# Another order of the head step in a two-block cross-attention and feed-forward kernel

### What does this kernel compute?

```python
def _L1_xattn_ref(hidden_states, encoder_hidden_states, Wq, Wk, Wv, Wo, gq, gk):
    ...
    q = (hidden_states @ Wq).reshape(B, Sq, H, D)
    k = (encoder_hidden_states @ Wk).reshape(B, Skv, H, D)
    v = (encoder_hidden_states @ Wv).reshape(B, Skv, H, D)
    q = rmsnorm(q, gq)
    k = rmsnorm(k, gk)
    scores = jnp.einsum('bqhd,bkhd->bhqk', q, k) * scale
    attn = jax.nn.softmax(scores, axis=-1)
    out = jnp.einsum('bhqk,bkhd->bqhd', attn, v)
    out = out.reshape(B, Sq, H * D)
    return out @ Wo
...
    x = x + jnp.tanh(g_xattn[0]) * _L0_xattn_ref(_layernorm(x, axis=-1), ctx_1024, L0_xattn_Wq, L0_xattn_bq, L0_xattn_Wk, L0_xattn_bk)
    x = x + jnp.tanh(g_ffn[0]) * _L0_ffn_ref(_layernorm(x, axis=-1), L0_ffn_gate_weight, L0_ffn_gate_up_proj, L0_ffn_down_proj)
    x = x + jnp.tanh(g_xattn[1]) * _L1_xattn_ref(_layernorm(x, axis=-1), ctx_1024, L1_xattn_Wq, L1_xattn_Wk, L1_xattn_Wv, L1_xattn_Wo, L1_xattn_gq, L1_xattn_gk)
    x = x + jnp.tanh(g_ffn[1]) * _L1_ffn_ref(_layernorm(x, axis=-1), L1_ffn_gate_w, L1_ffn_up_w, L1_ffn_down_w, L1_ffn_gate_s, L1_ffn_up_s, L1_ffn_down_s)
```

### What was edited?

Every engine gets another order within the head step. On TensorE step N is now: scores of N, queries of N + 1, pieces to turn, output of N - 3, context of N - 2, turned probabilities of N - 1, turned squares of N + 1. The context thus runs one step later than before, and so does the output. VectorE begins the step with the second reciprocal of N - 1, the low part of the output of N - 3 and the sum of the squares; the low parts of the probabilities of N - 2 stand between the two maxima. ScalarE begins with the high parts of the probabilities of N - 2. GpSimd normalises the probabilities of N - 1 at the start of the step, then raises the query sums to the power -0.5, then makes the low parts; the two instructions for the keys' low part become one, and one wait of the second normalisation goes. The context moves from bank 6 to bank 3, the turned pieces from bank 3 to bank 6, and the feed-forward block uses other banks. After the last head the output, context and probabilities that are left stand between parts of the first two gate and up products. The region `R` (working tiles of all blocks after the constants) begins at an address with the same remainder modulo 512 as `lnat`, 192 bytes further.

```diff
         zeros = place("zeros", [P, 512], BF16)
-        R = top[0]
+        R = top[0] + (lnat - top[0]) % 512
         def context_bank(N):
 
-            return bank[6]
+            return bank[3]
...
             if k in (0, 2 * FFT + 1):
-                return (2, 3)
-            return (4, 5) if k % 2 else (6, 7)
+                return (2, 4)
+            return (5, 3) if k % 2 else (6, 7)
...
             def softmax_norm(N, par, b):
 
                 pool.wait_ge(s_recip, 2 * N + b + 1)
-                if b == 1 and not (isinstance(N, int) and N == LAST):
-                    pool.wait_ge(s_bias, 2 * N + 3)
                 pm = Pm[par][:, b]
                 nc.gpsimd.tensor_tensor(pm, pm, prec[par][:, b, :].unsqueeze(2).broadcast_to([P, 2, SEQ]),
                                         ALU.mult).then_inc(s_norm, 1)
...
-                for b in range(2):
-                    ins = nc.gpsimd.tensor_tensor(lo[:, :, b], turned[:, :, b], hi[:, :, b], ALU.subtract)
-                    if b == 1:
-                        ins.then_inc(k_lo, 1)
+                nc.gpsimd.tensor_tensor(lo, turned, hi, ALU.subtract).then_inc(k_lo, 1)
 
             def head_pool(n, h, par, at):
 
                 N = n + h * HEADS
-                softmax_norm(N, par, 0)
+                if at != 0:
+                    softmax_norm(N - 1, 1 - par, 0)
+                    softmax_norm(N - 1, 1 - par, 1)
+                query_scale(N, par)
                 if at + 2 <= LAST:
+                    query_weights_low(N + 2)
                     keys_low(N + 2)
-                    query_weights_low(N + 2)
-                if at != LAST:
-                    query_scale(N + 1, 1 - par)
-                softmax_norm(N, par, 1)
+                if at == LAST:
+                    softmax_norm(N, par, 0)
+                    softmax_norm(N, par, 1)
...
             query_weights_low(1)
-            query_scale(0, 0)
             keys_low(1)
             all_heads(head_pool)
...
 
                 N = n + h * HEADS
-                if at not in (0, 1):
+                if at >= 2:
+                    probs_high(N - 2, 0)
+                    probs_high(N - 2, 1)
+                softmax_exp(N, par, 0, at in (0, 1))
+                if n in TURN:
+                    xt_high(h + 3, (6, 6), 1 - h, (TURN[n],))
+                if at == LAST:
                     out_high(N - 2)
-                softmax_exp(N, par, 0, at in (0, 1))
-                if at == LAST:
-                    softmax_exp(N, par, 1, False)
-                if at != LAST:
+                else:
                     query_high(N + 1)
                 if at == 0:
                     head_product_high(7)
-                else:
-                    probs_high(N - 1, 0)
-                    probs_high(N - 1, 1)
-                if at == HEADS + 1:
+                if at == HEADS + 2:
                     s.wait_ge(head_out, HEADS)
                     block_end(2, 0, tg[:, 2:3])
-                if at != LAST:
-                    softmax_exp(N, par, 1, at in (0, 1))
-                if n in TURN:
-                    xt_high(h + 3, (3, 3), 1 - h, (TURN[n],))
+                softmax_exp(N, par, 1, at in (0, 1))
+                if 2 <= at < LAST:
+                    out_high(N - 2)
 
             query_high(0)
             head_product_high(6)
             all_heads(head_act)
+            for b in range(2):
+                probs_high(LAST - 1, b)
             act_(table_out[:], ones[:], ACT.Silu).then_inc(silu_table, 1)
...
             ff_act(0, 0)
             out_high(LAST - 1)
-            ff_high(0, 0)
             for b in range(2):
                 probs_high(LAST, b)
+            ff_high(0, 0)
+            out_high(LAST)
             ff_act(0, 1)
-            ff_high(0, 1)
-            out_high(LAST)
             s.wait_ge(head_out, 2 * HEADS)
             block_end(3, 0, tg[:, 2:3])
+            ff_high(0, 1)
             for k in range(2, 2 * (FFT + 1)):
                 ff_act(k // (FFT + 1), k % (FFT + 1))
                 ff_high(k // (FFT + 1), k % (FFT + 1))
-                if k == 4:
+                if k == 3:
                     xt_high(5, (0, 1), 1)
...
 
                 N = n + h * HEADS
+                if at >= 1:
+                    softmax_recip(N - 1, 1 - par, 1)
+                if at >= 3:
+                    out_low(N - 3)
+                query_squares(N)
+                if at >= 2:
+                    probs_low(N - 2, 0)
                 softmax_bias(N, par, 0)
-                if at not in (0, 1):
-                    out_low(N - 2)
+                if at >= 2:
+                    probs_low(N - 2, 1)
+                k = h + 1
+                if n in BACK:
+                    residual(k, BACK[n], 6)
                 softmax_bias(N, par, 1)
+                if n in TURN:
+                    xt_low(k + 2, (6, 6), k % 2, (TURN[n],))
                 if at + 2 <= LAST:
                     query_weights_high(N + 2, 16 * (N + 3))
-                softmax_recip(N, par, 0)
-                if at + 2 <= LAST:
                     keys_high(N + 2)
                 if at != LAST:
                     query_low(N + 1)
                 if at == 0:
                     head_product_low(7)
-                else:
-                    probs_low(N - 1, 0)
-                    probs_low(N - 1, 1)
-                if at == HEADS + 1:
+                if at == HEADS + 2:
                     v.wait_ge(head_out, HEADS)
                     block_end(2, 1, tg[:, 2:3])
-                if at != LAST:
-                    query_squares(N + 1)
-                softmax_recip(N, par, 1)
...
                     V.tensor_copy(wfhi[:, WFT - 1, :], wff[:, WFT - 1, :]).then_inc(ff_hi, 1)
                     V.tensor_copy(wfhi[FFR:2 * FFR, WFT, :], wff[FFR:2 * FFR, WFT, :]).then_inc(ff_hi, 1)
-                k = h + 1
-                if n in BACK:
-                    residual(k, BACK[n], 3)
                 if n in STATS:
                     new_stats(k, STATS[n])
                 if n in APPLY:
                     ln_apply(8 + 2 * k + APPLY[n], (k % 2) * HTILES + 2 * APPLY[n])
-                if n in TURN:
-                    xt_low(k + 2, (3, 3), k % 2, (TURN[n],))
...
                 V.tensor_tensor(fhidlo[i % 2][r, :], fhid[i % 2][r, :], f32(fhidhi[i % 2][r, :]), ALU.subtract).then_inc(f_lo, 1)
 
-            ff_hidden(0, 0)
+            out_low(LAST - 2)
+            softmax_recip(LAST, LAST % 2, 1)
+            for b in range(2):
+                probs_low(LAST - 1, b)
             out_low(LAST - 1)
-            ff_low(0, 0)
             for b in range(2):
                 probs_low(LAST, b)
-            ff_hidden(0, 1)
-            ff_low(0, 1)
+            ff_hidden(0, 0)
+            ff_low(0, 0)
             out_low(LAST)
             v.wait_ge(head_out, 2 * HEADS)
             block_end(3, 1, tg[:, 2:3])
+            ff_hidden(0, 1)
+            residual(3, 0, 0)
+            new_stats(3, 0)
+            ff_low(0, 1)
+            residual(3, 1, 1)
+            new_stats(3, 1)
             for k in range(2, 2 * (FFT + 1)):
                 ff_hidden(k // (FFT + 1), k % (FFT + 1))
                 if k == FFT + 1:
                     v.wait_ge(f_down, FFT + 1)
                     for i in range(2):
                         xb = x[:, 2 * i:2 * i + 2, :].rearrange("p a b -> p (a b)")
-                        V.tensor_tensor(xb, bank[2 + i][:], xb, ALU.add).then_inc(x_new, 1)
-                if k == 2:
-                    residual(3, 0, 0)
-                    new_stats(3, 0)
+                        V.tensor_tensor(xb, bank[2 + 2 * i][:], xb, ALU.add).then_inc(x_new, 1)
                 ff_low(k // (FFT + 1), k % (FFT + 1))
                 if k == 2:
-                    residual(3, 1, 1)
-                    new_stats(3, 1)
+                    ln_half(5)
                 if k == 3:
-                    ln_half(5)
-                if k == 4:
                     xt_low(5, (0, 1), 1)
...
                 for b in range(2):
                     pe.wait_ge(s_norm, 2 * N + b + 1)
-                    if b == 0 and not (isinstance(N, int) and N == 0):
-                        pe.wait_ge(ctxo_lo, N)
                     if not (isinstance(N, int) and N == 0):
                         pe.wait_ge(p_lo, 2 * N - 1 + b)
                     for j in range(2):
 
             def weighted_context(N, H):
 
+                pe.wait_ge(ctxo_lo, N)
                 for b in range(2):
...
-            def ff_gate_up(H, i):
+            def ff_gate_up(H, i, parts=(0, 1)):
                 k = H * (FFT + 1) + i
                 G, U = gate_up_banks(k)
                 if 3 <= k < 2 * FFT + 1:
                     pe.wait_ge(f_h, k - 1)
                 c = tile_cols(H, HALF)
-                for j in range(2 if i < FFT else 1):
+                for j in parts if i < FFT else (0,):
...
                 scores(N)
                 if n == HEADS - 1 and h == 0:
```

(78 more changed lines are left out.)

### Where does the old version spend its time?

One profiled execution on the slowest core, in us unless ns is written; L12 is line 12 of the kernel. 1 busy time (PEld: TensorE's weight loads), 2 busy tenths in 40 slices (PEclk: granted clock), 3 DMA queues, 4 the chain that ended last, 5 costly groups with the idle time before them and its releaser, 6 DMA issues.

```text
span 572.1 us, 9331 instructions
## 1 busy us (share of the span) xinstructions
PE 553.7 (97%) x3013; PEld 457.7 (80%) x3013; DVE 437.4 (76%) x865; ACT 338.9 (59%) x919; POOL 342.7 (60%) x375
## 2 busy tenths in 40 slices
PE   8999999999999999997799999999999999999997
PEld 4778888888878888875688888887888887788886
DVE  3866777787678777857777788889899999964743
ACT  4878665656545655434666666666767655674332
POOL 4440667678666767304777777778788888830100
PEclk9999999999999999997899999999999999999999
DMA  7700464646456564300011111100000000000011
GB/s 248 288 1 10 115 173 132 177 157 169 137 141 191 163 181 160 120 9 11 19 56 48 47 46 47 33 21 10 19 19 21 18 19 20 10 1 1 1 38 37
DMA packets 38855, 44.55 MB, mean 78 GB/s; under 512 B 4668, under 2 KB 29948, under 8 KB 38556
## 3 DMA queue, kind: packets, MB, share of 16 engines
q1 hardware_dynamic: 38364, 44.02, 25.3%
q10 hardware_dynamic: 448, 0.01, 0.0%
HBM read 34.45 MB, written 9.57 MB: 77 GB/s over the span
## 4 chain that ended last, share of the span: by engine, by line
PE 60%; DVE 18%; DMA 7%; ACT 7%; issue 4%; SPq 2%; POOL 1%; DVEq 0%; ACTq 0%
PE bank L283 17%; PE bank L285 16%; PE bank L284 16%; DMA turned<-kblk 6%; PE bank L1442 3%; DVE act L991 3%; PE bank L1416 3%; DVE smax L1078 2%; SPq L388 2%; DVE hidlo L999 2%; DVE hid L995 2%; DVE qlo L1067 2%; DVE olo L1096 1%; ACT whi L699 1%; DVE PTlo L1091 1%
## 5 line engine op out<-in xcount | busy, mean ns | idle before, releaser
L533 POOL TENSOR_TENSOR Pm<-Pm,prec 128x512 f32<-128x512 f32 x64 | 69.2, 1081 | 47.2 <-DVE nbias L1082 31.3
L760 ACT ACTIVATE Pm<-bank,nbias,qsc 128x256 f32<-128x256 f32 x128 | 71.9, 576 | 40.4 <-DVE nbias L1082 40.4
L693 ACT ACTIVATE hidhi<-hid 128x512 fp32r<-128x512 f32 x48 | 30.4, 632 | 85.5 <-DVE hid L995 81.0
L283 PE MATMUL bank<-XThi,wlo 128*128 128x512 f32 x192 | 75.7, 394 | 0.0
L285 PE MATMUL bank<-XTlo,whi 128*128 128x512 f32 x192 | 75.7, 394 | 0.0
L284 PE MATMUL bank<-XThi,whi 128*128 128x512 f32 x192 | 75.6, 394 | 0.0
L991 DVE TENSOR_TENSOR act<-act,CE 128x512 f32<-128x512 f32 x48 | 51.9, 1082 | 21.7 <-ACT act L687 21.6
L489 POOL TENSOR_TENSOR wlo<-wraw,whi 128x768 fp32r<-128x768 f32 x24 | 45.9, 1916 | 34.4 <-ACT whi L699 33.5
L999 DVE TENSOR_TENSOR hidlo<-hid,hidhi 128x512 fp32r<-128x512 f32 x48 | 48.5, 1010 | 16.6 <-ACT hidhi L693 14.2
L1078 DVE TENSOR_REDUCE smax<-bank 128x2 f32<-128x512 f32 x64 | 43.8, 684 | 11.9 <-PE bank L285 11.9
L548 POOL TENSOR_TENSOR klo<-kraw,khi 128x256 fp32r<-128x256 f32 x64 | 45.7, 734 | 0.4 <-DVE khi L1062 0.4
(11 more groups left out here) (196 smaller groups left out, 1683.1 us busy)
## 6 DMA issues: line engine op xcount, KB each, us to landing
wraw<-in_moe SPq DMA_DIRECT2D x24, 384.0 KB, 7.3
turned<-kblk SPq DMA_DIRECT2D x32, 256.0 KB, 2.2
kraw<-turned SPq DMA_DIRECT2D x128, 64.0 KB, 2.0
wqraw<-in_wq SPq DMA_DIRECT2D x32, 128.0 KB, 2.1
CE<-combine SPq DMA_DIRECT2D x7, 512.0 KB
wo<-in_wo SPq DMA_DIRECT2D x1, 2048.0 KB, 13.6
wff<-in_wff SPq DMA_DIRECT2D x10, 192.0 KB, 2.5
x<-in_x SPq DMA_DIRECT2D x2, 512.0 KB, 7.5
```

Source lines behind the costliest of these rows:

```text
L283: mm(out, wl_, mhi, start=start, stop=False, skip_group_check=True)
L533: nc.gpsimd.tensor_tensor(pm, pm, prec[par][:, b, :].unsqueeze(2).broadcast_to([P, 2, SEQ]), ALU.mult).then_inc(s_norm, 1)
L760: act_(Pm[par][:, b, i, :], bank[4 + b][:, tile_cols(i, SEQ)], ACT.Exp, bias=nbias[:, b, i:i + 1], scale=qsc[par][:, 2 * b + i:2 * b + i + ...
```

### How long did it take before?

| | |
|---|---|
| time, median of 3 runs | 573.62 us (573.3 to 573.85) |
| the profiled execution | 574.05 us, span 572.1 us |
| TensorE matmuls (PE) busy | 553.7 us (97%) |
| VectorE (DVE) busy | 437.4 us (76%) |
| ScalarE (ACT) busy | 338.9 us (59%) |
| GpSimd (POOL) busy | 342.7 us (60%) |
| mean granted TensorE clock | 0.991 |
| chain that ended last | PE 60%, DVE 18%, DMA 7%, ACT 7%, issue 4%, POOL 1% |

### What did the forecast say?

TensorE was taken to bound the light heads and VectorE the later ones. 573.6 - 1 (light heads) - 2.8 (seven late heads) - 1.2 (turning heads and neighbours) + 1 (first heads) = 569.6 us, range 565 to 575 us.

### What happened to the run time?

Change in run time: +3.3%.

The changed kernel takes 592.52 us (median of 4 runs, 591.74 to 593.21) where the kernel before takes 573.46 us. The ratio is 1.0326, with a 95% interval of 1.0294 to 1.0357: slower by some 19 us, outside the range of the prediction. The profiled execution spans 589.9 us. (A ratio is given as it was worked out with its interval, and can differ a little from the quotient of two medians.)

A forecast was written before the change was run, and what follows sets the result against it.

The forecast's parts named there:

- These heads have no wait to lose: Light heads, 300 to 360 us: TensorE is busy for all 60 us, so at best 1 us in all is saved.
- the saving where the transposes stand together: Light heads: transposes of probabilities and squares now adjacent on TensorE save 0.05 us a head, 1 us in all.
- The late steps: Seven heads from 447.31 to 503.04 us: step falls from 7.96 us towards a VectorE floor near 7.55 us, saving 2.8 us.
- The new order gives each of these VectorE operations a neighbour that is ready.: Later heads: probabilities' low parts are a head old and the query sum comes first, the ground for saving 2.8 us.
- The deeper step: First heads: one deferred head output of about 1.4 us leaves less to fill the wait, 1 us lost; tail already full.
- The turned pieces and their neighbours: The heads that turn the first half, and their neighbours, were to save 1.2 us.
- The 192 bytes as nothing: The move of the working region by 192 bytes was counted as no change in time.
- The strongest way to slower: Query sum needed after one block of scores: TensorE waits some 0.2 us in each of 30 heads, 579 us; slower 0.21.

### Why was the prediction wrong?

The main cause of the 19 us is the new order on GpSimd. The change puts the two normalisations of the head before (2.0 us together) ahead of the power that scales the next scores, and takes away the wait that kept one of them out of the way of VectorE's small operations. With the power put back ahead of the normalisations, and the first normalisation made to wait for the first bias, and everything else of the change kept (the order on TensorE, VectorE and ScalarE, the deeper context, the banks, the 192 bytes), the kernel takes 576.99 us in place of 592.52 us: 15.5 of the 19 us. The exchange alone gave 7.6 us (584.93 us), the wait then 7.9 us. Put into the kernel before, a similar order (the second normalisation ahead of the power, its wait gone) alone costs 10.9 us (584.42 us against 573.5 us). The mended order isn't the old one, in which one normalisation stood early in the step and one at its end, so the 15.5 us are what the changed order costs against a better one for the same kernel.

How it costs: the exponentials of a head need the bias, the bias needs the power of the query sum; behind the exponentials come, on ScalarE, the high part and the squares of the next queries, then on VectorE their low part and the cast of feed-forward weights, then on GpSimd these weights' low part, the normalisations and the next power. In the changed kernel the late steps, those that split feed-forward weights (18 to 27), repeat this ring in 8.3 us, and GpSimd holds 4.0 us of it, though it sits idle for 60.5 us elsewhere in the head stage. TensorE has 7.2 us of work or less for such a step and waits for the rest.

Point by point, where the light steps are those from 300 to 360 us (4 to 11), in which TensorE was busy all the time before:

- "These heads have no wait to lose" (the light steps). Wrong in both directions. A busy TensorE with a step of 7.20 us says nothing on how near the ring through the other engines is: the exchange on GpSimd lengthened the light steps of the kernel before to 7.51 us. In the changed kernel steps 4 to 6 kept 7.2 us, but steps 11 and 12, at 7.2 us before, took 8.4 us. And the saving where the transposes stand together was put at 0.05 us a head, which was too small: with GpSimd's order mended, steps 4, 6, 8 and 10 took 6.92 us, those between 7.40 to 7.65 us, and the eight light steps were 0.12 us shorter in the mean, with TensorE busy for 59.59 us of 60. That this is TensorE's order is argued; no run had that order alone.
- The late steps were costed by the sum of VectorE's work (93.56 us busy in 100, a floor near 7.55 us): seven heads would save 2.8 us. This is the step that failed. It takes the engine with the most work to set the step under any order, and leaves out what the power would stand behind in GpSimd's queue. The same seven steps (23 to 29) took 65.6 us, 9.4 us each, where they took 55.7 us, 8.0 us each. The 10 steps from 18 to 27 took 84.81 us where they took 76.17 us, with VectorE less busy than before.
- "The new order gives each of these VectorE operations a neighbour that is ready." The operands were ready, but what ran on the other engine at that moment was not looked at. Nor does the query sum come first, as was said: a reciprocal and the low part of an output (0.67 us) stand before it. The query sum of four columns lasted 0.17 us at its shortest and 0.61 us in the median of the changed kernel (0.29 us in the kernel before), because GpSimd normalises at that moment. With the power first it was the first bias that was held, 0.89 us in place of 0.16 us, until a wait moved the normalisation behind it. That the change takes away a wait of GpSimd for this bias stands in the diff and was not costed.
- The deeper step was to cost 1 us in the first heads, which have less to fill their waits, and nothing more in the tail. The size is in part luck, for the places were the other way round. Steps 0 and 1 became 1.45 us shorter; up to 1.0 us of that is TensorE's clock, since the old order with a granted clock of 1.00 there took 14.41 us in place of 15.40 us (the kernel with the 192 bytes alone). What follows the start of step 31 became 2.69 us longer, and steps 28 to 30 became 4.06 us longer, 2.9 us of it in step 29.
- The turned pieces and their neighbours, a gain of 1.2 us: it didn't come in the changed kernel, where the 16 steps from 2 to 17 lost 6.5 us. With GpSimd mended they gained 2.5 us on the kernel before.
- The 192 bytes as nothing: right, 573.76 us with them alone (ratio 0.9987, 0.9956 to 1.0017).
- The strongest way to slower was a query sum that comes too late for the queries, at 579 us. The wait was there, larger than priced (22.0 us in 23 times), but it wasn't the cause: with the sum put first on VectorE this wait fell to 7.4 us and the kernel took 595.48 us. The likely reason is that the same exponentials waited for the power.

What is left when GpSimd's order is mended is 3.4 us by the medians (ratio 1.0044, 1.0013 to 1.0074). By the step times of its profiled execution (span 577.5 us against 572.1 us), steps 28 to 30 are 3.5 us longer, the work from the start of step 31 on 2.8 us longer, and steps 18 to 27 1.7 us, while steps 0 to 17 are 4.3 us shorter. Another 1.7 us lie before the first head step, where executions differ that much without any edit that acts there. Step 29 alone is 3.2 us longer (11.73 us against 8.48 us): TensorE is idle for 2.52 us before its queries, and its granted clock is 0.66 in the 5 us from 495 us. The late steps stand on VectorE, busy 96.98 us from 400 to 500 us, and part of that is time in which it is held beside GpSimd. Which of its places costs most was not settled: moving the casts and statistics to another place in the step left the time at 576.28 us. Nor was the keys' low part taken apart again, one GpSimd instruction of 1.28 us where there were two of 0.73 us; VectorE's casts ran beside it, and no run shows what it costs.

### What carries over to other kernels?

When an order is changed on several engines that share a step, write down the ring that closes on itself from one step to the next, with every operation that stands in an engine's queue before a link of it, and compare its length with the step. Sums of busy time are only the other bound: here every engine became less busy while the kernel became slower. Operations of 2 us whose result is needed later belong behind a 1 us one that the ring needs (worth 7.6 us here), and a wait that looks superfluous may be what keeps a long GpSimd instruction from starting just before a short VectorE one (7.9 us here). The longest wait on the bottleneck engine need not be the cause; remove it alone and see.

### What did the runs show of the hardware?

- A VectorE instruction of two or four columns can last as long as what is left of a GpSimd instruction. The bias of 128x2 took 0.16 us at its shortest and 0.89 us when a normalisation had started 0.16 us earlier, and both ended within 0.01 us of each other. The cast of 128x384 took 0.45 us in the mean before, 0.95 us in the changed kernel and 1.33 us with the power first and the normalisation behind the bias; in the last it ran beside the keys' low part (a cast of 1.40 us from 418.23 us, the low part of 1.27 us from 418.14 us). The reductions from PSUM kept 0.68 us in every kernel. The Trainium skill states such a rule in "SBUF — State Buffer", section "Who interferes with whom": VectorE and GpSimd share a pair of ports as an exclusive lock, casts and scalar operations can need it, operations with two inputs in SBUF need it against a GpSimd instruction that reads SBUF, reductions don't, and who comes second is blocked for the whole of the other's instruction. The trace agrees, by the ends of the bias and the normalisation at 450.56 and 450.55 us and by the reductions.
- TensorE's clock can fall after an idle stretch. In the changed kernel TensorE sat idle for 2.27 us before the queries of step 29, and the granted clock was 0.50, its lower level of 1.2 GHz, from 507.5 to 510.9 us, and 1.00 (2.4 GHz) again after. The 0.94 and 0.63 below are means over stretches that hold some of both. The query matmuls lasted 0.63 us in place of 0.39 us, and the six of them took 2.69 us from start to start of what follows, where they take 1.46 us in the step from 441.21 us. In steps of 8.3 us, with idle pieces of 1 us, it stayed at 1.00. The stretches (start:end, length, busy us of each engine, granted clock):

```profile
504.00:508.00 4.00, 1.73 (x13) 1.55 (x12) 3.97 (x8) 0.29 (x1) 3.74 (x5) 0.94 0.00 0
508.00:512.00 4.00, 4.00 (x15) 3.15 (x15) 2.30 (x7) 1.95 (x6) 0.56 (x1) 0.63 0.02 4
512.00:516.00 4.00, 4.00 (x34) 3.92 (x33) 3.32 (x8) 3.58 (x9) 3.15 (x4) 1.00 0.00 0
```
